# Expert tiles of a fused convolution, attention and MoE kernel: one control word per tile, alternating PSUM banks and split sums in steps without attention, earlier stores, 2 KB weight rows

## What was changed

- The tile's row and expert are packed in one word, row * 8 + expert, which SyncE reads once and takes apart with a shift and a mask. VectorE computes it in the table of tiles.
- From tile 207 (the steps without attention) the three expert PSUM banks alternate between the old ones and those of attention, so TensorE waits for the tile before the last to be emptied instead of the last.
- In steps with experts and no attention, VectorE's combining sums come in two halves, one slot apart, and the indices of the next chunk two slots earlier.
- The store of a tile's result is issued 7 slots after its load instead of 8.
- The first weights are laid out so that a partition's row in memory is 2 KB instead of two of 1 KB.

```diff
@@ -748,15 +748,16 @@
     T_STEP, T_IMG = STEP_TILES, EXPERT_TILES
     T_ALL = T_IMG * B
     AHEAD, RING = 6, 4
+    ALONE = (STEPS - IMG_CHUNKS - 1) * T_STEP
     assert T_IMG % AHEAD == 0 and T_IMG % RING == 0
-    HID_LAG, OUT_LAG, STORE_LAG = 1, 2, 8
+    HID_LAG, OUT_LAG, STORE_LAG = 1, 2, 7
     SCATTER = 16 * TOP_K * SUBS
     REGION = N + P
     BUFFER = E * REGION
     x_v = x.rearrange("b (h p) y x -> b p h (y x)", p=P)
     conv_v = conv.rearrange("(h p) (b n) -> b p h n", p=P, b=B)
     out_v = out.rearrange("b (h p) y x -> b p h (y x)", p=P)
-    w1_v = d["w_1"].rearrange("e (h p) n -> e p h n", p=P)
+    w1_v = d["w_1"].rearrange("e p (h n) -> e p h n", h=HALVES)
     BODY, REST = CHUNK - SHIFT, SHIFT
     slots = nc.dram_tensor("slots", (2 * BUFFER, C), F32, kind="Internal").ap()
 
@@ -858,7 +859,6 @@
         words_f = sb("words_f", [1, 2, IMG_CHUNKS + 1])
         words = sb("words", [1, 2, STEPS + 1], I32)
         row_in = sb("row_in", [1, T_ALL], I32)
-        w1_of = sb("w1_of", [1, T_ALL], I32)
 
         xs = sb("xs", [P, AHEAD, C])
         xs_t = sb("xs_t", [P, 2, HALVES, P])
@@ -963,7 +963,7 @@
         pe_gate, act_gate = sem("c_pe_gate"), sem("c_act_gate")
         block = ctx.enter_context(nc.Block())
         WEIGHTS, TABLES, EXPERTS = 21, 8, 4
-        FRONT_K, BACK_K, ROUTE_K, PLACE_K, TABLE_K = 2, 11, 13, 7, 15
+        FRONT_K, BACK_K, ROUTE_K, PLACE_K, TABLE_K = 2, 11, 13, 7, 16
 
         def steps(step, flush=None):
 
@@ -1007,6 +1007,16 @@
         def columns(i):
 
             return i % IMG_CHUNKS * CHUNK + SHIFT, (i + 1) % IMG_CHUNKS * CHUNK
+
+        def banks(g):
+
+            if g < ALONE or g % 2 == 0:
+                return pt, ph, py
+            return fa[:, 0, :], fa[:, 1, :], ga[:, 0, :]
+
+        def free(g):
+
+            return g if g < ALONE else g - 1
 
         def key_bank(j):
 
@@ -1071,8 +1081,8 @@
             def expert_slot(m, t):
                 g = tile(m, t, 0)
                 if g is not None:
-                    row = sp.value_load(row_in[0:1, g:g + 1], min_val=0, max_val=2 * BUFFER - P)
-                    e = sp.value_load(w1_of[0:1, g:g + 1], min_val=0, max_val=E - 1)
+                    word = sp.value_load(row_in[0:1, g:g + 1], min_val=0, max_val=E * (2 * BUFFER - P) + E - 1)
+                    row, e = upto(word >> 3, 2 * BUFFER - P), upto(word & (E - 1), E - 1)
                     at_least(sp, hid_ready, g - AHEAD + 1)
                     sp.dma_start(xs[:, g % AHEAD, :], slots[bass.ds(row, P), :]).then_inc(xs_in[g % AHEAD], 16)
                     sp.dma_start(w1[:, g % AHEAD, :, :], w1_v[e, :, :, :]).then_inc(xs_in[g % AHEAD], 16)
@@ -1255,7 +1265,7 @@
                 if g is not None:
                     act.wait_ge(xs_turned, g + 1)
                     at_least(act, hid_ready, g - 1)
-                    act.activation(xs_t[:, (par + t) % 2, :, :].rearrange("p h n -> p (h n)"), pt[:, 0:C],
+                    act.activation(xs_t[:, (par + t) % 2, :, :].rearrange("p h n -> p (h n)"), banks(g)[0][:, 0:C],
                                    ACT.Copy).then_inc(xs_kept, 1)
                 g = tile(m, t, HID_LAG)
                 if g is not None:
@@ -1263,7 +1273,7 @@
                     at_least(act, y_ready, g - 1)
                     e = who(t, HID_LAG)
                     for f in range(HALVES):
-                        last = act.activation(hid_t[:, (par + t + 1) % 2, f, :], ph[:, f * P:(f + 1) * P], ACT.Gelu,
+                        last = act.activation(hid_t[:, (par + t + 1) % 2, f, :], banks(g)[1][:, f * P:(f + 1) * P], ACT.Gelu,
                                               bias=b1[:, e, f:f + 1])
                     last.then_inc(hid_kept, 1)
 
@@ -1422,7 +1432,7 @@
 
                     r = g % RING
                     at_least(dve, ys_out[r], g // RING * 16)
-                    dve.tensor_tensor(ys[:, r, :], py[:, 0:C], b2[:, who(t, OUT_LAG), :], ALU.add)\
+                    dve.tensor_tensor(ys[:, r, :], banks(g)[2][:, 0:C], b2[:, who(t, OUT_LAG), :], ALU.add)\
                        .then_inc(y_kept, 1)
 
             def places(i, par, img):
@@ -1509,8 +1519,9 @@
                                                  ALU.mult, ALU.add))
                 chained(dve.tensor_tensor(rows_f[:, 2, :], rows_f[:, 2, :], rows_f[:, 1, :], ALU.mult))
                 at = slice(img * T_IMG, (img + 1) * T_IMG)
-                dve.tensor_scalar(row_in[:, at], rows_f[:, 2, :], first_row, None, ALU.add)
-                dve.tensor_copy(w1_of[:, at], own)
+                chained(dve.tensor_scalar(rows_f[:, 2, :], rows_f[:, 2, :], float(E), E * first_row,
+                                          ALU.mult, ALU.add))
+                dve.tensor_tensor(row_in[:, at], rows_f[:, 2, :], own, ALU.add)
 
                 for w in range(2):
                     for j in range(IMG_CHUNKS + 1):
@@ -1719,6 +1730,27 @@
                     if exp:
                         expert_slot(m, t, m % 2, who)
 
+                def index_ahead():
+                    if c == 0:
+                        combine_index(0)
+                    if c + 1 < STEPS:
+                        combine_index(c + 1)
+
+                def sums(first, end):
+                    if first == 0:
+                        dve.wait_ge(acc_in, (c + 1) * 16)
+                    for u in range(first, end + 1):
+                        if u < end:
+                            dve.wait_ge(got_in[u], (c + 1) * 32)
+                            dve.scalar_tensor_tensor(acc[:, u, :], got[:, 0, u, :], gate_hist[:, c, u:u + 1],
+                                                     acc[:, u, :], ALU.mult, ALU.add).then_inc(acc_half, 1)
+                        if u > first:
+                            v = u - 1
+                            dve.wait_ge(acc_half, c * SUBS + v + 1)
+                            dve.scalar_tensor_tensor(acc[:, v, :], got[:, 1, v, :],
+                                                     gate_hist[:, c, SUBS + v:SUBS + v + 1],
+                                                     acc[:, v, :], ALU.mult, ALU.add).then_inc(acc_done, 1)
+
                 if routes:
                     take_logits(i - 1)
                 if att:
@@ -1731,30 +1763,22 @@
                 slot(1)
                 if att:
                     divide(i, 1)
+                if com and exp and not att:
+                    index_ahead()
                 slot(2)
                 if front:
                     keep_k(i + 1)
                 slot(3)
                 if routes:
                     route(i - 1)
+                if com and exp and not att:
+                    sums(0, SUBS // 2)
                 slot(4)
-                if com and c == 0:
-                    combine_index(0)
-                if com and c + 1 < STEPS:
-                    combine_index(c + 1)
-                if com:
-                    dve.wait_ge(acc_in, (c + 1) * 16)
-                    for u in range(SUBS + 1):
-                        if u < SUBS:
-                            dve.wait_ge(got_in[u], (c + 1) * 32)
-                            dve.scalar_tensor_tensor(acc[:, u, :], got[:, 0, u, :], gate_hist[:, c, u:u + 1],
-                                                     acc[:, u, :], ALU.mult, ALU.add).then_inc(acc_half, 1)
-                        if u > 0:
-                            v = u - 1
-                            dve.wait_ge(acc_half, c * SUBS + v + 1)
-                            dve.scalar_tensor_tensor(acc[:, v, :], got[:, 1, v, :],
-                                                     gate_hist[:, c, SUBS + v:SUBS + v + 1],
-                                                     acc[:, v, :], ALU.mult, ALU.add).then_inc(acc_done, 1)
+                if com and (att or not exp):
+                    index_ahead()
+                    sums(0, SUBS)
+                elif com:
+                    sums(SUBS // 2, SUBS)
                 if routes and new_image:
                     places(i - 1, 1 - par, (i - 1) // IMG_CHUNKS)
                 if front:
@@ -1795,27 +1819,27 @@
                 g = tile(m, t, 0)
                 if g is not None:
                     pe.wait_ge(xs_in[g % AHEAD], (g // AHEAD + 1) * 32)
-                    at_least(pe, xs_kept, g)
+                    at_least(pe, xs_kept, free(g))
                     for h in range(HALVES):
-                        last = turn(pt[:, h * P:(h + 1) * P], xs[:, g % AHEAD, h * P:(h + 1) * P])
+                        last = turn(banks(g)[0][:, h * P:(h + 1) * P], xs[:, g % AHEAD, h * P:(h + 1) * P])
                     last.then_inc(xs_turned, 1)
                 g = tile(m, t, HID_LAG)
                 if g is not None:
                     pe.wait_ge(xs_kept, g + 1)
-                    at_least(pe, hid_kept, g)
+                    at_least(pe, hid_kept, free(g))
                     r = g % AHEAD
                     for f in range(HALVES):
                         for h in range(HALVES):
```

(8 more changed lines are left out.)

## The computation

```python
t = _to_tokens(x)
t = t + _L1_attn_ref(_ln_t(t), ...)     # windows of 64, 8 heads, shifted by 32
t = t + _L1_ffn_ref(_ln_t(t), ...)
...
logits = tokens.astype(jnp.float32) @ router_w.astype(jnp.float32).T
probs = jax.nn.softmax(logits, axis=-1)
rw, re = jax.lax.top_k(probs, TOP_K)                        # 2 of 8
rw = rw / jnp.maximum(rw.sum(-1, keepdims=True), 1e-12)
...
for e in range(E):
    h = jax.nn.gelu(tokens @ w1[e] + b1[e], approximate=False)
    y = h @ w2[e] + b2[e]
    out = out + combine[:, e:e + 1] * y
```

## The kernel as it stood

| what | value |
|---|---|
| time, median of 3 runs | 3845.16 us (3836.03 to 3848.27) |
| profiled execution, its own time | 3837.12 us |
| its span | 3835.1 us |
| PE, DVE, ACT, POOL busy | 3266.6, 2920.1, 1731.9, 1987.5 us |
| `w<-in_w`, loads of first weights | x288, 256.0 KB each, 3.5 us to landing |
| `xs<-slots`, loads of tokens | x288, 128.0 KB each, 2.4 us to landing |
| `results<-ys`, stores | x288, 128.0 KB each |

### Its profile

One profiled execution on the slowest core, in us unless ns is written; L12 is line 12 of the kernel. 1 busy time (PEld: TensorE's weight loads), 2 busy tenths in 40 slices (PEclk: granted clock), 3 DMA queues, 4 the chain that ended last, 5 costly groups with the idle time before them and its releaser, 6 DMA issues.

```text
span 3835.1 us, 70789 instructions
## 1 busy us (share of the span) xinstructions
PE 3266.6 (85%) x21394; PEld 2532.2 (66%) x21394; DVE 2920.1 (76%) x7338; ACT 1731.9 (45%) x3521; POOL 1987.5 (52%) x1974
## 2 busy tenths in 40 slices
PE   5899989998999888885888799998899899986771
PEld 2667667776777666663665577777677777775651
DVE  2988998999898999994778777776788778863223
ACT  2555545555555555552333244443444344442331
POOL 2666666666766676762354433334354445444226
PEclk9999999999999999997888799998999899998995
DMA  6999999999999999993121244444465465566875
GB/s 225 401 408 411 394 387 411 411 403 379 403 410 410 402 403 400 404 401 106 56 67 61 93 138 143 139 133 155 139 186 183 137 193 187 165 183 190 240 208 181
DMA packets 454653, 992.02 MB, mean 259 GB/s; under 512 B 76340, under 2 KB 253940, under 8 KB 453128
## 3 DMA queue, kind: packets, MB, share of 16 engines
q0 software_dynamic: 192000, 675.39, 45.5%
q1 hardware_dynamic: 262280, 312.11, 25.7%
HBM read 825.79 MB, written 161.52 MB: 257 GB/s over the span
## 4 chain that ended last, share of the span: by engine, by line
PE 22%; DVE 14%; issue 5%; ACT 4%; POOL 4%; SPq 3%; DMA 2%; ACTq 0%; DVEq 0%; POOLq 0%
PE pa L1809 4%; PE py L1818 4%; PE ga L1882 3%; DVE prob L1613 2%; PE ga L1929 2%; PE fa L1872 2%; PE pf L1943 2%; PE ga L1792 2%; DVE ln_stats L1536 2%; DVE prob L1606 1%; POOL got L1223 1%; POOL slots L1152 1%; DVE top L1605 1%; PE ga L1922 1%; DVE total L1611 1%
## 5 line engine op out<-in xcount | busy, mean ns | idle before, releaser
L351 POOL DMA_INDIRECT rows<-table,idx_all x1152 | 1101.1, 956 | 597.2 <-DVE mixed_sb L523 349.3
L684 PE MATMUL ps_conv<-sampled,weights 128*128 128x256 f32 x4608 | 1100.2, 382 | 0.0
L523 DVE SCALAR_TENSOR_TENSOR ps_acc<-rows,wts_all,ps_acc 128x256 f32<-128x256 f32 x2304 | 956.8, 484 | 137.3 <-ACT ps_acc L379 112.9
L684 PEld LDWEIGHTS ps_conv<-sampled,weights 128*128 128x128 f32 x4608 | 837.7, 192 | 91.5
L379 ACT ACTIVATE ps_acc<-rows,wts_all 128x256 f32<-128x256 f32 x1152 | 534.1, 476 | 614.0 <-DMA rows<-table,idx_all 444.2
L523 DVE SCALAR_TENSOR_TENSOR mixed_sb<-rows,wts_all,ps_acc 128x256 f32<-128x256 f32 x1152 | 499.5, 475 | 0.0
L671 PE MATMUL ps_turn<-ident,mixed_sb 128*128 128x128 f32 x2304 | 371.2, 284 | 148.7 <-DVE mixed_sb L523 144.5
L671 PEld LDWEIGHTS ps_turn<-ident,mixed_sb 128*128 128x128 f32 x2304 | 255.5, 142 | 339.0 <-DVE mixed_sb L523 290.8
L1164 POOL TENSOR_TENSOR ln_rs<-ln_var,c_power 128x4 f32<-128x4 f32 x64 | 66.5, 1041 | 652.6 <-DVE ln_var L1542 652.6
L1818 PE MATMUL py<-w,hid_t 128*128 x1152 | 326.2, 408 | 83.7 <-DVE ys L1425 53.6
L1223 POOL DMA_INDIRECT got<-results,cidx x256 | 258.0, 1008 | 268.9 <-DVE acc L1755 174.3
(11 more groups left out here) (194 smaller groups left out, 4502.2 us busy)
## 6 DMA issues: line engine op xcount, KB each, us to landing
w<-in_w SPq DMA_DIRECT2D x288, 256.0 KB, 3.5
xs<-slots SPq DMA_DIRECT2D x288, 128.0 KB, 2.4
results<-ys SPq DMA_DIRECT2D x288, 128.0 KB
table<-tok SPq DMA_DIRECT2D x68, 512.0 KB, 8.7
rows<-table,idx_all POOLq DMA_INDIRECT x1152, 11.5
raw<-in_x SPq DMA_DIRECT2D x8, 2048.0 KB, 11.2
conv_raw<-conv_sb SPq DMA_DIRECT2D x32, 512.0 KB, 8.0
firsts<-first SPq DMA_DIRECT2D x32, 512.0 KB
```

The costliest lines, as they stand in the source:

```text
L351: pool.indirect_dma_start(rows[:, g % RING, :], None, tables[b], bass.IndirectOffsetOnAxis(idx_all[:, par, r, j, q, t:t + 1], 0))\
L523: ins = dve.scalar_tensor_tensor(mixed_sb[:, g % (2 * MIX), :] if corner == CORNERS - 1 else ps_acc[:, g % (2 * ACCS), :], rows[:, g % RIN ...
L684: last = pe.matmul(ps_conv[:, s % 2, m, :], weights[:, t, h, m * P:(m + 1) * P], sampled[:, pair % FILES, h, :], start=(t == 0 and h == 0 ...
```

## Forecast, written ahead of the run

SyncE was taken to wait on TensorE in steps with attention and to set the pace without it. Eight steps without attention, some 4.8 us less each, give 38 us, for a forecast of 3807 us, range 3790 to 3832 us.

## Timing with the edit

Change in run time: -1.6%.

The changed kernel takes 3781.18 us (median of 4 runs, 3770.15 to 3785.75) where the kernel before, measured beside it, took 3841.12 us (4 runs): a ratio of 0.9843, 95% interval 0.9826 to 0.9859, or about 60 us less. The forecast was 3807 us, with 3790 us as the lower end of its range. The profiled execution of the changed kernel is the fastest of its runs (3770.15 us), so its span is 67.1 us shorter than that of before, a little more than the medians differ.

What follows compares the result with a forecast made beforehand.

Steps and rivals of the forecast that it cites:

- SyncE's own program limits the steps without attention: In steps without attention, SyncE loads tiles 2.95 us apart without waiting, while TensorE takes only 2.29 us a tile.
- The gain per step: Each of eight steps without attention falls from 28.7 us to about 24 us, some 4.8 us less.
- The read: One word read less per tile on SyncE saves 0.6 us, net of shift and mask; nine tiles give 5.4 us.
- The 0.7 us that the forecast allowed for stalls: In a step without attention, the allowance between 23.3 us on SyncE and the forecast of about 24 us.
- its result for a step on SyncE: A step without attention would take 23.3 us on SyncE, from 28.7 us less 5.4 us for nine tiles.
- TensorE's side gains little while SyncE is slower: Split sums and alternating banks keep TensorE's stalls small, but by themselves gain little while SyncE is the slower.
- nothing comes before 3450 us: In steps with attention SyncE's savings become more waiting, so word, earlier store and wider rows bring next to nothing there.
- the DMA engines would carry the same bytes sooner: In steps without attention the DMA engines must move the same bytes sooner, eased by the stores and wider rows.
- The way to end slower: The sums' first half, a slot earlier, waits for gathered rows and delays tile results every step, leaving about 3860 us.

## Afterwards

### Why the forecast had the direction and the limit right, and the size too small

The kernel went from 3841 to 3781 us, 60 us or 1.6% less; 38 us had been forecast (from 3845 us, the time known then), with 3807 us as the time and 3790 us as the lower end. The main cause is the packed word in SyncE's program. With the two reads put back and all else changed, the kernel took 3822.3 us, 41 us more than with one; with one read as the only change it took 3807.4 us, 32 us less than before. In the traces, which differ by 67 us, the 29 us beyond the forecast lie in four places: 7 us in the seven steps without attention, 4 us in the one in which the experts' work ends, 16 us at three image starts, for which nothing had been forecast, and 2 us elsewhere.

- **That SyncE's own program limits the steps without attention: right.** Its token loads were 2.95 us apart with no wait while TensorE needed 2.29 us a tile. They are now 2.22 us apart, and the seven steps 33 to 40 take 162.7 us instead of 203.2 us. With the read back and banks, rows, sums and stores as changed, they take 201.3 us. The clock granted to TensorE was 0.95 in these steps before and is 1.00 now, but SyncE waited only 1.3 us in all seven steps for other engines before, so that is not what made them shorter.
- **The gain per step, put at 4.8 us: it was 5.8 us.** The term that was mis-sized is SyncE's time per tile. The read was estimated at 0.6 us; as the only change its removal brought the tiles from 2.95 to 2.30 us apart, 0.65 us. And the weight load's and the store's issue got shorter, 384 to 333 ns and 465 to 423 ns, which nobody had counted; with 1 KB rows both are long again and the steps take 24.0 us instead of 23.2 us. Nine tiles thus gave 6.6 us a step and not 5.4 us. The 0.7 us that the forecast allowed for stalls was about right: what a step takes beyond nine tile spacings of 2.95 and 2.22 us rose from 2.5 to 3.2 us (means of the seven steps). That its result for a step on SyncE, 23.3 us, was met (23.2 us) is luck in part: the step it started from took 28.7 us, where the seven took 29.0 us on average.
- **That TensorE's side gains little while SyncE is slower: wrong at the end of the experts' work.** There SyncE has issued its last load and waits for the last tiles with their stores, and the speed at which TensorE's tiles come out of its banks counts. From step 40 to 41 it is 34.7 us before and 25.8 us after; with the old banks alone put back it was 32.0 us, and the kernel took 3787.2 us, 6 us more. With the word alone it stayed at 34.6 us, at a granted clock of 0.98 against 0.89 before, so the clock is not the cause here. And once SyncE needs only 2.2 to 2.3 us a tile, the two limits are level: with the word alone steps took 25.1 us. Of the 1.9 us above 23.2 us, 0.8 us is what 1 KB rows cost; the other 1.1 us is time that SyncE waits for TensorE and VectorE, 1.8 us a step there against 0.7 us with the 1 KB rows put back alone. Which part of the change spares it these waits is not shown: with the old banks, the undivided sums or the later stores put back alone, steps stayed at 23.0 to 23.1 us, and no two of them were put back together.
- **That nothing comes before 3450 us: wrong by 11 us in the trace, and 4.4 us more came at the third image start, around 3450 us.** The forecast reasoned that SyncE is ahead of TensorE in the steps with attention, which is so, with 384 us of waiting for the weight buffers before and 309 us after. It overlooked that SyncE's program is in order, so that at an image's start the last stores stand behind SyncE's wait for the scattered rows, 20.6 us in one piece at the start of step 17. VectorE ran out of result buffers and waited 4.7 us for a store to land, TensorE paused once more, and the clock granted to it stayed at 0.50 some ten us longer: 3.8 of the 6.1 us that this start lost are TensorE's work at the lower clock. The store a slot sooner takes that wait away: steps 16 to 17 and 24 to 25 took 50.0 and 49.8 us instead of 56.1 and 55.0 us, and with the stores put back to 8 slots 55.7 and 54.3 us. At the third start the store accounts for 2.0 of the 4.4 us. In the measured time the kernel with the later stores was only 4.5 us slower (3785.7 us), and no slower in its ratio to the kernel before (0.9842 against 0.9843), so the effect is shown in the traces and not in the medians.
- **That the DMA engines would carry the same bytes sooner: right.** Their share in the steps rose from 0.78 to 0.93 at 234 and 291 GB/s; 2 KB rows were little part of it, since with 1 KB rows they carried 285 GB/s at 0.90 and the kernel took 3780.1 us.
- **The way to end slower, sums a slot early that wait for gathered rows: did not occur.** With the sums in one piece the kernel took 3778.8 us, the same within the spread.

Taken away one at a time from the changed kernel, the word costs 41 us, the banks 6 (at the edge of what the runs resolve), the stores, the rows and the split sums nothing that the medians resolve. All four others taken away at once cost 26 us (3807.4 against 3781.2 us), more than the 10 us of banks and stores one by one, which suggests that parts of them stand in for each other. Which these are stays open.

### What to carry to other kernels

When an in-order engine paces a loop, find its whole program per turn, with register reads and address work, not only its transfers: here 1.77 of the 2.95 us lay outside the three issues, and one read less was worth 0.65 us a tile. Then ask what comes next as the limit (here TensorE at 2.29 us), and look separately at the ends of the loop, where the pace-setter has run out of work and the engine behind it sets the time. A wait in such a program also holds up everything behind it, here stores whose buffers other engines needed; put them ahead of it. And price a pause of TensorE by the granted clock behind it too: at the image start above it was 3.8 of the 6.1 us.

### What the runs showed that was not expected

- The issue of SyncE's store took 465 ns before (457 ns with the word alone) and 423 ns after, though the store itself is the same; the weights in 1 KB rows, put back alone, brought it to 458 ns. The issue of the weight load went from 384 to 333 ns with 2 KB rows. What ties the store's issue to the load ahead of it was not tried.
- A read of one word from SBUF by SyncE took 271 ns in one place and 486 ns in the next one of the same form (medians, the kernel before), plus 152 ns of register work each.
- Steps 8 to 16 took 425 us in the trace of the changed kernel, 427 us in that of before and 430 to 431 us in the six others. The kernels with the old banks and with the sums in one piece run the same program there as the changed kernel, so those 5 to 6 us are no effect of the change; their cause stayed unexplained, and they are as large as the effects of banks and stores. That is why these are read from the stretches of the traces rather than from the medians alone.
